# Layer 2's folds on four row groups in one block with normalisation and queries; fp8 weights loaded while routing; ternary weights quantised in layer 2's projection, last stage merged

**Profiler page.** How to read it: one execution, slowest core, us unless ns; L and a number is a source line. 1 busy time by engine, 2 the same in 40 slices (tenths; PEclk the granted TensorE clock), 3 DMA queues, 4 the chain that set the end, 5 groups by cost and what they waited for, 6 DMA issues and landing times. The chain is left out here.

```text
span 2632.6 us, 41852 instructions
## 1 busy us (share of the span) xinstructions
PE 2376.1 (90%) x14288; PEld 1634.0 (62%) x14288; DVE 1792.6 (68%) x2972; ACT 951.7 (36%) x1301; POOL 1471.6 (56%) x854
## 2 busy tenths in 40 slices
PE   5979999998899997999999889987878799999955
PEld 5645555556799886555555679976544555555542
DVE  6856777762499896677777229974576577777557
ACT  2213444442233332454444223322221344444412
POOL 2747888893155551688889305531100188898900
PEclk9988999999799998899999969987889899999977
DMA  7553453524344333244443334410100444435110
GB/s 247 200 149 93 98 117 87 123 71 143 83 120 126 116 112 86 63 113 105 99 117 76 117 95 113 118 30 17 48 1 0 94 103 103 114 90 120 33 48 15
DMA packets 113498, 250.36 MB, mean 95 GB/s; under 512 B 45798, under 2 KB 69334, under 8 KB 112176
## 3 DMA queue, kind: packets, MB, share of 16 engines
q1 hardware_dynamic: 113392, 248.96, 35.9%
HBM read 226.13 MB, written 22.78 MB: 95 GB/s over the span
## 5 line engine op out<-in xcount | busy, mean ns | idle before, releaser
L1043 DVE TENSOR_REDUCE at_mx<-at_pm 112x1 f32<-112x500 f32 x1152 | 722.2, 668 | 298.0 <-PE at_pm L855 297.5
L830 POOL TENSOR_TENSOR at_pp<-at_p 125x896 f32<-125x896 f32 x288 | 631.6, 2194 | 180.7 <-ACT at_p L1019 180.5
L1019 ACT ACTIVATE at_p<-at_sc 125x896 f32<-125x896 f32 x576 | 497.9, 915 | 606.1 <-PE at_sc L889 606.0
L900 PE MATMUL at_cx<-at_p,keys_v 125*64 125x448 f32 x2304 | 495.7, 551 | 0.0
L837 POOL TENSOR_TENSOR at_pp<-at_pp 125x896 f32<-125x896 f32 x192 | 405.9, 2114 | 11.5
L855 PE MATMUL at_pm<-keys_kr,at_qr 64*112 64x500 f32 x1152 | 293.5, 455 | 26.7 <-DVE at_mx L1043 18.4
L855 PEld LDWEIGHTS at_pm<-keys_kr,at_qr 64*112 64x112 f32 x1152 | 142.1, 175 | 225.1 <-DVE at_mx L1043 164.2
L1825 POOL TENSOR_TENSOR ex_al<-ex_a,ex_ah 128x896 fp32r<-128x896 f32 x64 | 137.6, 2150 | 241.4 <-ACT ex_ah L1798 241.4
L900 PEld LDWEIGHTS at_cx<-at_p,keys_v 125*64 125x64 f32 x2304 | 140.2, 136 | 209.0 <-issue 170.8
L880 PE MATMUL at_sc<-at_qh,keys_kh 64*125 64x448 f32 x1152 | 221.4, 370 | 0.0
L889 PE MATMUL at_sc<-at_shift,at_pick 64*125 64x448 f32 x1152 | 219.4, 367 | 0.0
(11 more groups left out here) (310 smaller groups left out, 3803.7 us busy)
## 6 DMA issues: line engine op xcount, KB each, us to landing
keys_kr<-keys_turned_high SPq DMA_DIRECT2D x96, 375.0 KB, 8.8
keys_kh<-keys_turned_high SPq DMA_DIRECT2D x96, 375.0 KB, 5.1
keys_kl<-keys_turned_low SPq DMA_DIRECT2D x96, 375.0 KB, 7.3
keys_v<-keys_roped SPq DMA_DIRECT2D x48, 375.0 KB
ex_cx<-choice SPq DMA_DIRECT2D x32, 336.0 KB, 4.8
ex_cx<-choice SPq DMA_DIRECT2D x32, 224.0 KB, 4.3
ex_cx<-choice SPq DMA_DIRECT2D x16, 448.0 KB, 4.5
w_f<-in_Wg SPq DMA_DIRECT2D x32, 192.0 KB, 2.7
```

The costliest lines, as they stand in the source:

```text
L830: nc.gpsimd.tensor_tensor(pp[:, slot, :, :], p[:, 2 * i % SLOTS, :, :], p[:, (2 * i + 1) % SLOTS, :, :], ALU.add).then_inc(paired.sem, 1)
L900: last = nc.tensor.matmul(cx[64 * z:64 * z + 64, 0, 0:W], v[:, u, c, :], p[:, c % SLOTS, z, :], start=c == 0, stop=c == KC - 1)
L1019: nc.scalar.activation(p[:, c % SLOTS, :, :], sc[0:KP, c % 2, :, 0:W], ACT.Exp).then_inc(exped.sem, 1)
L1043: nc.vector.tensor_reduce(mx3[:, u, at:at + 1], pm[0:PW, m % 2, 0:MW], AX.X, ALU.max).then_inc(maxread.sem, 1)
```

**Starting point.**

- median of 3 runs: 2639.74 us
- profiled execution, its time: 2634.41 us
- its span: 2632.6 us
- TensorE matmul busy: 2376.1 us (90%)
- VectorE busy: 1792.6 us (68%)
- ScalarE busy: 951.7 us (36%)
- GpSimd busy: 1471.6 us (56%)
- mean granted TensorE clock: 0.93 of full speed
- moved by DMA: 250.36 MB, mean 95 GB/s

**Reference program.**

```python
def _L2_xattn_ref(q, latent_kv, Wq, Wkv_expand, Wout):   # 16 heads of 16, causal, so only the first 56 context rows count
    qp = q @ Wq.T
    k, v = jnp.split(latent_kv @ Wkv_expand.T, 2, axis=-1)
    ...
    return out @ Wout.T

def _L3_ffn_ref(x, w_gate, w_up, w_down):
    def _quant_weight(w):
        scale = jnp.mean(jnp.abs(w)) + EPS
        return jnp.clip(jnp.round(w / scale), -1.0, 1.0), scale
    def _quant_act(x):
        s = jnp.max(jnp.abs(x), axis=-1, keepdims=True) / 127.0 + EPS
        return jnp.clip(jnp.round(x / s), -128.0, 127.0), s
    def _qlinear(x, w):
        wq, ws = _quant_weight(w)
        xq, xs = _quant_act(x)
        return jnp.einsum('bsi,oi->bso', xq, wq) * xs * ws
    gate = jax.nn.silu(_qlinear(x, w_gate))
    return _qlinear(gate * _qlinear(x, w_up), w_down)

x = x + _L2_xattn_ref(_layernorm(x), ctx_512, ...)
x = x + _L3_ffn_ref(_layernorm(x), ...)
```

**Modification.** Layer 2's fold weights are packed by the host in four groups of 32 rows (16 used), loaded by one DMA issued in the last body of layer 1's experts, and folded with the row groups in turn; folds, normalisation, transposes and queries share one block. The raw fp8 weights are loaded with the first expert weights, while the routing runs. Layer 3's raw weights are loaded in layer 2's causal attention, summed and rounded in layer 2's projection, stored as bf16 and loaded back in layer 3's projection. Layer 3's feed-forward is one block; the scaling step of each activation's rounding moves to ScalarE, and the clips of the activations fall away.

```diff
...
-def fold_mha(K, ins):
...
-                for name, a in (("wq", wq), ("wk", wk), ("wv", wv), ("wout", wout)):
-                    sp.dma_start(a[:, :, :], ins[f"{name}2"].rearrange("(h j) n -> j h n", j=HD)).then_inc(loaded.sem, 16)
...
-                pe.wait_ge(loaded.sem, loaded.at(64))
-                for g in range(4):
-                    for h in range(4 * g, 4 * g + 4):
-                        for c in range(2):
-                            at = (h - 4 * g) * 128 + c * 64
-                            last = nc.tensor.matmul(bank[:, g, at:at + 64], wq[:, h, c::2], wk[:, h, :], start=True, stop=True)
...
+def mha_queries(K, weights, qT):
...
+        def rows(r):
+            return slice(32 * r, 32 * r + HD)
...
+                def output_fold(u):
+                    for e in range(2):
+                        for r in range(GROUPS):
+                            last = nc.tensor.matmul(bank[64 * (r % 2):64 * (r % 2) + 64, output_bank(u, r), e * D:(e + 1) * D],
+                                                    wv[rows(r), 2 * u + e, :], wout[rows(r), 2 * u + e, :], start=True, stop=True)
                     last.then_inc(made.sem, 1)
-                for g in range(4):
-                    for h in range(4 * g, 4 * g + 4):
-                        at = (h // 2 - 2 * g) * 256
-                        last = nc.tensor.matmul(bank[64 * (h % 2):64 * (h % 2) + 64, 4 + g, at:at + 256], wv[:, h, :], wout[:, h, :],
-                                                start=True, stop=True)
-                    last.then_inc(made.sem, 1)
+                pe.wait_ge(loaded.sem, loaded.at(16))
+                for i in range(GROUPS):
+                    for c in range(2):
+                        for r in range(GROUPS):
+                            last = nc.tensor.matmul(bank[:, r, i * 128 + c * DC:i * 128 + (c + 1) * DC], wq[rows(r), i, c::2], wk[rows(r), i, :],
+                                                    start=True, stop=True)
+                last.then_inc(made.sem, 1)
+                output_fold(0)
+                for t in range(NT):
+                    pe.wait_ge(norm.normed.sem, norm.normed.at(t + 1))
+                    if t % 2 == 0:
+                        pe.wait_ge(kept.sem, kept.at(t // 2 + 1))
+                    to, _ = turned_x(t // 2)
+                    for c in range(2):
+                        last = nc.tensor.transpose(to[:, c, t % 2 * 128:(t % 2 + 1) * 128], K.xn[:, t, c::2], K.ident[:, :])
+                    if t % 2 or t == NT - 1:
+                        last.then_inc(xturned.sem, 1)
+                pe.wait_ge(low.sem, low.at(GROUPS))
+                output_fold(1)
+                pe.wait_ge(xlow.sem, xlow.at(XB))
+                for a in range(H // 2):
+                    if a in (2, 3):
+                        pe.wait_ge(kept.sem, kept.at(GROUPS + 2 * (a - 1)))
+                    if a >= 4:
+                        pe.wait_ge(qkept[a % 2].sem, qkept[a % 2].at((a - 4) // 2 + 1))
+                    to = query_banks(a)
+                    for k, (c, w, x) in enumerate((c, w, x) for c in range(2) for w, x in ((K.Ah, K.xh), (K.Ah, K.xl), (K.Al, K.xh))):
+                        for n in range(2):
+                            last = nc.tensor.matmul(to[:, n, 0:HN], w[:, a, c, :, :].rearrange("p z d -> p (z d)"),
+                                                    x[:, c, n * HN:(n + 1) * HN], start=k == 0, stop=k == 5)
+                    last.then_inc(qmade.sem, 1)
...
+            @block.scalar
+            def _(act):
+                def keep_output(u):
+                    act.wait_ge(made.sem, made.at(2 + u))
+                    for r in range(GROUPS):
+                        half = slice(64 * (r % 2), 64 * (r % 2) + 64)
+                        nc.scalar.copy(K.Bt[half, 4 * u + r // 2:4 * u + r // 2 + 3:2, :],
+                                       bank[half, output_bank(u, r), :].rearrange("p (e o) -> p e o", e=2)).then_inc(kept.sem, 1)
+                act.wait_ge(made.sem, made.at(1))
+                for r in range(GROUPS):
+                    nc.scalar.copy(own(K.Ah, r), folded(r)).then_inc(high.sem, 1)
+                norm.scalar(act)
+                keep_output(0)
+                for b in range(XB):
+                    act.wait_ge(xturned.sem, xturned.at(b + 1))
+                    have, to = turned_x(b)
+                    nc.scalar.copy(K.xh[:, :, to], have).then_inc(xhigh.sem, 1)
+                keep_output(1)
+                for a in range(0, H // 2, 2):
+                    act.wait_ge(qmade.sem, qmade.at(a + 1))
+                    nc.scalar.copy(qT[:, a, :].rearrange("p (n s) -> p n s", n=2), query_banks(a)[:, :, 0:HN]).then_inc(qkept[0].sem, 1)
...
+                for r in range(GROUPS):
+                    dve.wait_ge(high.sem, high.at(r + 1))
+                    nc.vector.tensor_tensor(own(K.Al, r), folded(r), own(K.Ah, r).bitcast(F32), ALU.subtract).then_inc(low.sem, 1)
+                for b in range(XB):
+                    dve.wait_ge(xhigh.sem, xhigh.at(b + 1))
+                    have, to = turned_x(b)
+                    nc.vector.tensor_tensor(K.xl[:, :, to], have, K.xh[:, :, to].bitcast(F32), ALU.subtract).then_inc(xlow.sem, 1)
...
-def queries(K, qT, ahead=None):
...
+def project(K, ahead=None, ternary=None):
...
+                if ternary is not None:
+                    for k in range(3):
+                        sp.wait_ge(ready.sem, ready.at(k + 1))
+                        sp.dma_start(K.ternary_rows[k], q[:, k, :]).then_inc(stored.sem, 16)
+                    sp.wait_ge(stored.sem, stored.at(48))
...
+                    if ternary is not None and t == 1:
+                        pe.wait_ge(rowed.sem, rowed.at(2))
+                        nc.tensor.matmul(tot[:, 0:3], ones[:, :], sums[:, :], start=True, stop=True).then_inc(total.sem, 1)
...
+                def sum_rows():
+                    nc.vector.memset(ones[:, :], 1.0).then_inc(rowed.sem, 1)
+                    dve.wait_ge(loaded.sem, loaded.at(48))
+                    for k in range(3):
+                        last = nc.vector.tensor_reduce(sums[:, k:k + 1], w[:, k, :], AX.X, ALU.add, apply_absolute_value=True)
+                    last.then_inc(rowed.sem, 1)
+                def scales():
+                    dve.wait_ge(total.sem, total.at(1))
+                    link(nc.vector.tensor_scalar(ws[:, :], tot[:, 0:3], 1.0 / (128 * 2048), EPS, ALU.mult, ALU.add))
+                    link(nc.vector.reciprocal(rws[:, :], ws[:, :]))
+                def quantise(k):
+                    link(nc.vector.tensor_scalar(w[:, k, :], w[:, k, :], rws[:, k:k + 1], MAGIC, ALU.mult, ALU.add))
+                    link(nc.vector.tensor_scalar(w[:, k, :], w[:, k, :], -MAGIC, 1.0, ALU.add, ALU.min))
+                    nc.vector.tensor_scalar(q[:, k, :], w[:, k, :], -1.0, None, ALU.max).then_inc(ready.sem, 1)
+                if ternary is not None:
+                    sum_rows()
                 for t in range(NT):
                     dve.wait_ge(made.sem, made.at(t + 1))
                     nc.vector.tensor_tensor(K.x[:, t, :], K.x[:, t, :], bank[:, t % 4, 0:D], ALU.add).then_inc(added.sem, 1)
+                    if ternary is not None and 1 <= t <= 3:
+                        if t == 1:
+                            scales()
+                        quantise(t - 1)
...
+                ahead(sp)
...
+    for p, (rows, n) in enumerate(weights.raw):
+        sp.dma_start(weights.q[:, p, :].rearrange("p (a d) -> p a d", a=n), rows.rearrange("(a p) d -> p a d", p=128)).then_inc(K.count("fw_loaded").sem, 16)
...
-                    if isinstance(j, int) and j == 0:
-                        name, n = raw[p]
-                        sp.dma_start(q[:, p, :].rearrange("p (a d) -> p a d", a=n), name.rearrange("(a p) d -> p a d", p=128)).then_inc(qloaded.sem, 16)
...
+                    if p == NP - 1 and ahead is not None:
+                        ahead(sp)
...
-                        dve.wait_ge(qloaded.sem, qloaded.at(16 * (p + 1)))
+                        dve.wait_ge(qloaded.sem, qloaded.at(16 * NP))
...
+def load_ternary_back(K, sp):
+    for k in range(3):
+        sp.dma_start(K.ternary_q[:, k, :], K.ternary_rows[k]).then_inc(K.count("tw_back").sem, 16)
...
-def ffn_ternary_weights(K, ins, gT, uT, dT, ws):
+def ffn_ternary(K, q, gT, uT, dT, ws):
...
+                def whole(n, src, out):
+                    dve.wait_ge(rounded.sem, rounded.at(n + 1))
+                    return nc.vector.tensor_scalar(out, src, -MAGIC, None, ALU.add)
...
+                def front(t):
+                    dve.wait_ge(silued.sem, silued.at(t + 1))
+                    dve.wait_ge(upped.sem, upped.at(t + 1))
+                    nc.vector.scalar_tensor_tensor(h[:, t % 2, :].rearrange("p (n i) -> p n i", n=2), up[:, :, :], us[:, t:t + 1],
```

(197 more changed lines are left out.)

123 lines of the change are left out of this document (45 added, 78 removed).

**Outcome.** Change in run time: -3.1%.

The changed kernel took 2558.44 us (median of 4 runs, 2557.0 to 2561.58) beside 2639.25 us of the kernel before (4 runs): a ratio of 0.9685, 95% interval 0.9668 to 0.9702, so 80.8 us less.

What follows compares the result with a forecast made beforehand. At three places bearing on the end, one engine's chain was taken to set the time: layer 2's start, expert stages, last stage. 17 + 8 + 31 - 2 = 54 us gained, giving 2586 us, between 2564 and 2608.

Steps and rivals of the forecast that it cites:

- layer 2's start: From layer 1's experts to layer 2's first query: earlier weights, faster folds and two fewer block borders gain about 17 us.
- the expert stages: Layers 0 and 1: VectorE's first scale search no longer waits for a raw fp8 load; 4 us each, 8 us.
- the last stage: Layer 3's feed-forward: first gated product 27 us sooner, loop 5.3 instead of 5.96 us a tile, 4.5 us more; 31 in all.
- stores: Layer 2's projection: sums and ternary rounding moved there should hide; 2 us charged for storing the weights.

**Why the prediction was right in direction and wrong in size.**

The prediction was 2586 us and faster, by 17 us at layer 2's start, 8 in the expert stages, 31 in the last stage, less 2 for stores: 54 us. The kernel took 2558.44 us, 80.8 less. By the two traces the four terms were 21.2, 22.1, 34.3 and 0 us, 77.6 together. Of the 23.6 us that were missing, 14.1 lie in the expert stages; with that one term right the sum would have given about 2572 us.

- **The expert stages are the step that failed.** VectorE rounds the fp8 weights of a later stage beside the experts' tiles, and the prediction said that its first scale search waits for a raw fp8 load that stands in the queue behind the routing weights. It priced that wait as part of an 11 us transfer, mostly hidden, at 4 us in each of two layers. VectorE in fact waited 16.5, 16.1 and 5.5 us, and three times and not twice, since layer 0's experts run in two phases, each with a load of its own. 22.1 us were won: 9.2 at layer 0's start (from the first gate matmul to the weighing of the first tile 14.9 us before, 5.7 after), another 4.6 in the rest of layer 0, and 8.3 in layer 1. VectorE's program has the scale search ahead of the first tile's product, so this wait, for data that TensorE does not need, held the product back, and TensorE sat 8.04 us idle for it in layer 0. What the change could not take away is the wait for the routing weights themselves, 14.4 us in all. Putting the three loads back alone cost 24 to 26 us; putting them back ahead of the twelve broadcasts of the routing weights cost 6 to 8. These were measured apart from the changed kernel; reckoned from the kernel before that ran beside them it is 28.5 to 32.2 and 10.6 to 14.3 us. Either way 17.9 us lie between the two, and these are the place in the queue and not the megabyte: issued last, the load was usable 16 us after the block's first broadcast was issued. The wait view of that one line, asked before predicting, would have shown the 38.1 us.
- **Layer 2's start: the mechanism was right, the fold was sized too large.** The first fold, the product of two weight matrices head by head, was given 5 to 7 us, and the queries were to come 17 us sooner. The fold took 2.11 us, and 21.2 us were won: about 8 by starting sooner after the experts (3.8 us behind the last copy of their output instead of 11.6), and about 13 between the start of the fold and the first query (12.95 us instead of 26.41). Two things compound in the fold. With neighbours on different row groups the same 64 instructions took 3.69 us at a granted clock of 0.50, where the kernel before took 13.91 at the same clock; with the weights there when the block begins, after 1.68 us of idle TensorE, the granted clock was 1.00, and they took 2.11. Each was tested alone. The first fold in the order of one row group behind the other cost 8.4 us beside the unaltered kernel. The load issued at the block's start cost 6.8 us by its trace, and 5.5 to 7.8 by the times (10.1 to 13.8 reckoned from the kernel before that ran beside it). What joining the blocks gave was not tested alone. The square root behind ScalarE's four copies did lengthen the normalisation as forecast (2.58 us of idle VectorE ahead of its reciprocal), but the chain through the fold stayed short.
- **The last stage: the mechanism was right, the loop was sized too long.** Forecast were 27 us to the first gated product and 5.3 us a tile; measured were 27.6 us and 4.33. Of the 27.6, 21.9 were won by the first tile of x to be rounded: before the change VectorE summed and rounded the ternary weights from 2540.49 to 2559.51 us and then idled for 3.06, and the first tile came 29.3 us after the projection's last addition; now it comes 7.4 us after. TensorE's transposes, ScalarE's copy and the down matmul do bind the loop as predicted, with one wait of 1.10 us per tile on that copy, but from 2520 to 2538 us the granted clock was 1.00, which the estimate did not count on (from 2600 to 2612 us of the kernel before it was 0.86). The loop gave 11.0 us by its last product; 4.3 of them went back behind it, where the last two tiles' transposes and down matmuls are left over at a granted clock of 0.57. All this is read from the traces: no run takes the moved weights, the joined block and the scaling on ScalarE apart.
- **The stores charged with 2 us cost next to nothing.** The sums and the rounding of the ternary weights hid in layer 2's projection, 27.4 us against 27.25, and VectorE idled 0.62 us ahead of the block behind it instead of 0.32.
- **The granted clock through layer 3's attention was no lower.** From 2050 to 2420 us it was 0.99 before and 1.00 after, with TensorE busy for 359.6 and 368.6 of the 370 us.

The main cause of the gain is that work which stood on the one chain between two large stages was moved beside work that keeps TensorE busy, or made shorter: 34.3 us in the last stage, by the traces alone, and 21.2 at layer 2's start, in part tested by runs. The main cause of the miss is a queue position that had been priced as a transfer: 22.1 us measured in the expert stages against 8 forecast.

**What to carry to other kernels.**

For every load that a stage needs, ask the trace for the idle time of the engine that reads it, and count the loads, not the layers; a load behind broadcasts can wait for what stands before it (here it was usable 16 us after the block's first issue instead of 6). Where an engine's program has side work ahead of the main work, a wait for the side work's data holds back both: issue that load before the main data's, or, better, a stage earlier. Work that one engine does alone between two stages can be nearly free beside a stage that another engine fills, if its own busy time fits there (17.8 us of VectorE in 27.4 here: 6.61 for the sums and three times 3.74 for the rounding).

**What the runs showed of the hardware that was not expected.**

Fold matmuls on 16 rows went from 217 ns an instruction (13.91 us for 64) to 58 ns (3.69 us) at the same granted clock by standing on four row groups in turn, 3.8 times, and to 33 ns (2.11 us) at the full clock. That it was the order, and not the new place of the weights, shows in the run that changed only the order of the first fold: away from the borders between row groups its neighbours started 0.21 us apart at a granted clock of 0.50, just as in the kernel before, and 0.12 us apart at 1.00. In the other order a whole round of four, one on each row group, began every 0.21 us at 0.50 and every 0.12 us at 1.00: four took the time of one.

A delay ahead of a short piece of TensorE work can cost twice: with the fold's weights loaded at the block's start TensorE was idle for 7.0 us instead of 1.7, the granted clock in the fold was 0.50 instead of 1.00, and the fold took 1.6 us longer as well.
